# Last two layer norms of a graph network: centring by TensorE products, groups of four tiles, a store per group

### What is the reference?

```python
N, E, D = 3125, 100000, 128
x = layernorm(x + transformer_conv_2_layers(x, edges))          # untouched by the change
x = layernorm(x + mean_aggregate_linear(x, src, dst))           # untouched
x = layernorm(x + gine_3_layers(x, edges, edge_attr, weight))   # untouched

def L3(x, W, b, a, ln_w, ln_b, edge):                           # the stage of the change
    h = x @ W.T + b
    src, dst = edge[0], edge[1]
    z = (h @ a[:D])[src] + (h @ a[D:])[dst]
    edge_e = exp(-leaky_relu(z, 0.2))
    h_prime = segment_sum(edge_e[:, None] * h[dst], src, num_segments=N)
    mu = mean(h_prime, -1);  var = mean(square(h_prime - mu), -1)
    h_norm = (h_prime - mu) * rsqrt(var + 1e-5) * ln_w + ln_b
    return elu(h_norm)

x = layernorm(x + L3(x, ...))                                   # (x - mean) / sqrt(var + 1e-5), no weight
return x                                                        # (3125, 128) f32
```

### What does the change do?

The last tile of the attention aggregation is handled in five column pieces on VectorE, and TensorE's products of that tile wait for the piece that they read. After the aggregation, `turn_back` and `gat_nodes` are replaced by one block. TensorE multiplies each tile of the sum by the matrix I - 1/D, which turns and centres it at once; ScalarE squares the result by groups of four tiles, VectorE sums the squares. TensorE then multiplies each tile again, by the same matrix with its columns scaled by the norm's weight. VectorE applies the inverse deviation and the bias per tile, ELU and the residual per group (the exponential on ScalarE), and the group's mean; ScalarE squares with that mean as bias and sums in the same instruction. The last scaling is split: six tiles on ScalarE, nineteen on VectorE, and each group of four tiles has its own store. `QUADS` is the list of groups (0,4), (4,8), ..., (24,25); `BANKS` is 7, `NT` 25, `NP` 3200.

```diff
--- before.py
+++ after.py
@@ -1558,6 +1558,8 @@
 
         inv_deg = s12[:, 0:NT]
 
+        PIECES = [(0, 1024), (1024, 2048), (2048, 2560), (2560, 3072), (3072, NP)]
+
         def by_src(feat, attention, cin):
 
 
@@ -1663,16 +1665,22 @@
                             if n < 5:
                                 dve.wait_ge(cin[n], 16)
                             dve.wait_ge(cin[(n + 5) % R], 16 * ((n + 5) // R + 1))
-                            if attention:
+                            if attention and n < NT - 1:
                                 nc.vector.tensor_tensor(own, upto, own, ALU.subtract).then_inc(diff, 1)
                                 dve.wait_ge(e_ready, n + 1)
                                 dve.wait_ge(diff, n + 1)
                                 nc.vector.scalar_tensor_tensor(own, e_buf[n % 2], 3e38, own, ALU.min, ALU.mult).then_inc(own_ready, 1)
+                            elif attention:
+                                dve.wait_ge(e_ready, n + 1)
+                                for k, (lo, hi) in enumerate(PIECES):
+                                    nc.vector.tensor_tensor(own[:, lo:hi], upto[:, lo:hi], own[:, lo:hi], ALU.subtract).then_inc(diff, 1)
+                                    dve.wait_ge(diff, n + k + 1)
+                                    nc.vector.scalar_tensor_tensor(own[:, lo:hi], e_buf[n % 2][:, lo:hi], 3e38, own[:, lo:hi], ALU.min, ALU.mult).then_inc(own_ready, 1)
                             else:
                                 nc.vector.scalar_tensor_tensor(own, upto, 1.0, own, ALU.mult, ALU.subtract, accum_out=edges_of[:, n:n + 1]).then_inc(diff, 1)
                             if n in between:
                                 between[n]()
-                        dve.wait_ge(own_ready if attention else diff, NT)
+                        dve.wait_ge(own_ready if attention else diff, NT - 1 + len(PIECES) if attention else NT)
 
                     @block.scalar
                     def _(act):
@@ -1686,6 +1694,8 @@
                         for n in range(NT):
                             pe.wait_ge(own_ready if attention else diff, n + 1)
                             for lo in range(0, NP, 512):
+                                if attention and n == NT - 1:
+                                    pe.wait_ge(own_ready, n + 1 + [lo < hi for _, hi in PIECES].index(True))
                                 ins_ = nc.tensor.matmul(psum[:, lo:min(lo + 512, NP)], feat[:, n * D:(n + 1) * D], counts[n % R][:, lo:min(lo + 512, NP)],
                                                         start=n == 0, stop=True, skip_group_check=True)
                             ins_.then_inc(mm_done, 1)
@@ -1793,46 +1803,109 @@
                     link(nc.vector.tensor_scalar(steep, flat, -1.0, None, ALU.mult))
                     link(nc.vector.tensor_scalar(flat, flat, -0.2, None, ALU.mult))
         by_src(skip, True, gat_in)
-        turn_back(lambda to, of: nc.tensor.transpose(to, of, ident[:, :]),
-                  lambda t: nc.vector.tensor_reduce(small[:, 100 + t:101 + t], psum[:, t * D:(t + 1) * D], AX_X, ALU.add))
-
-        def gat_nodes(link, on_act):
-            ln_mean, ln_var, ln_inv, ln_tmp = (small[:, 100 + k * NT:100 + (k + 1) * NT] for k in range(4))
-            bc = lambda c: c.unsqueeze(2).to_broadcast([P, NT, D])
-            row = lambda r: r.unsqueeze(1).to_broadcast([P, NT, D])
-
-            def norm(src, dst, scratch, sqrt, summed=False):
-                if not summed:
-                    link(nc.vector.tensor_reduce(ln_mean, src, AX_X, ALU.add))
-                link(nc.vector.tensor_scalar(ln_mean, ln_mean, 1.0 / D, None, ALU.mult))
-                link(nc.vector.tensor_tensor(dst, src, bc(ln_mean), ALU.subtract))
-                link(nc.vector.tensor_tensor(scratch, dst, dst, ALU.mult))
-                link(nc.vector.tensor_reduce(ln_var, scratch, AX_X, ALU.add))
-                link(nc.vector.tensor_scalar(ln_var, ln_var, 1.0 / D, LN_EPS, ALU.mult, ALU.add))
-                sqrt(ln_var, ln_tmp)
-                link(nc.vector.reciprocal(ln_inv, ln_tmp))
-                link(nc.vector.tensor_tensor(dst, dst, bc(ln_inv), ALU.mult))
-
-            norm(psum[:, 0:NP].rearrange("p (t d) -> p t d", d=D), skip3, hh3, on_act(ACT.Sqrt), True)
-            link(nc.vector.tensor_tensor(skip3, skip3, row(lnwb[:, 0:D]), ALU.mult))
-            link(nc.vector.tensor_tensor(skip3, skip3, row(lnwb[:, D:]), ALU.add))
-
-            link(nc.vector.tensor_scalar(hh, skip[:, :], 0.0, None, ALU.min))
-            on_act(ACT.Exp)(hh, g_flat)
-            link(nc.vector.tensor_scalar(skip[:, :], skip[:, :], 0.0, -1.0, ALU.max, ALU.add))
-            link(nc.vector.tensor_tensor(skip[:, :], skip[:, :], g_flat, ALU.add))
-            link(nc.vector.tensor_tensor(hh3, skip3, x3, ALU.add))
-            norm(hh3, x3, skip3, on_act(ACT.Sqrt))
-        lv, lt = small[:, 100 + NT:100 + 2 * NT], small[:, 100 + 3 * NT:100 + 4 * NT]
-        node_math(gat_nodes, [(ACT.Sqrt, lv, lt, {}), (ACT.Exp, hh, g_flat, {}), (ACT.Sqrt, lv, lt, {})])
-
-        out_done = sem("out_done")
-        with nc.Block() as block:
-            @block.sync
-            def _(sp):
-                sp.dma_start(out.rearrange("(p t) d -> p (t d)", t=NT)[0:96, :], x[0:96, :]).then_inc(out_done, 16)
-                sp.dma_start(out.rearrange("(p t) d -> p (t d)", t=NT)[96:NODES_P, :], x[96:NODES_P, :]).then_inc(out_done, 16)
-                sp.wait_ge(out_done, 32)
+        elu_in, elu_out, grown = area(NPF, NPF), area(2 * NPF, NPF), area(3 * NPF, NPF)
+        elu_out3, grown3, elu_in3 = (t.rearrange("p (t d) -> p t d", d=D) for t in (elu_out, grown, elu_in))
+        centre_w, centre_lnw = area(4 * NPF + 256, D), area(4 * NPF + 512, D)
+        var1, inv1, var2, inv2, off2, mean2 = (small[:, 100 + k * NT:100 + (k + 1) * NT] for k in range(6))
+        lnw_row, lnb_row = lnwb[:, 0:D], lnwb[:, D:]
+        squares = area(5 * NPF, NPF)
+        squares_3 = squares.rearrange("p (t d) -> p t d", d=D)
+        ACT_SCALES = [t for t in range(NT) if t % 4 == 3]
+
+        with ExitStack() as ph:
+            step, lifted, weights, centred, squared1, vared, rooted, weighted, least, grew, summed, squared2, vared2, rooted2, off_ready, scaled_a, scaled_v, out_done = fresh(
+                ph, "final_step", "lifted", "final_weights", "centred", "squared1", "vared", "rooted", "weighted", "least", "grew", "summed",
+                "squared2", "vared2", "rooted2", "off_ready", "scaled_by_act", "scaled_by_dve", "out_done")
+            with nc.Block() as block:
+                @block.sync
+                def _(sp):
+                    rows = out.rearrange("(p t) d -> p t d", t=NT)
+                    for g, (lo, hi) in enumerate(QUADS):
+                        sp.wait_ge(scaled_v, sum(t < hi and t not in ACT_SCALES for t in range(NT)))
+                        later(sp, scaled_a, sum(t < hi for t in ACT_SCALES))
+                        sp.dma_start(rows[:, lo:hi, :], x3[0:NODES_P, lo:hi, :]).then_inc(out_done, 16)
+                    sp.wait_ge(out_done, 16 * len(QUADS))
+
+                @block.scalar
+                def _(act):
+                    for k in range(0, BANKS, 2):
+                        at = slice(512 * k, min(512 * (k + 1), NP))
+                        nc.scalar.copy(agg_T[:, at], psum[:, at]).then_inc(lifted, 1)
+                    for lo, hi in QUADS:
+                        act.wait_ge(centred, hi)
+                        nc.scalar.activation(squares[:, lo * D:hi * D], psum[:, lo * D:hi * D], ACT.Square).then_inc(squared1, 1)
+                    act.wait_ge(vared, 1)
+                    nc.scalar.activation(inv1, var1, ACT.Sqrt).then_inc(rooted, 1)
+                    for g in range(len(QUADS) + 1):
+                        if g < len(QUADS):
+                            lo, hi = QUADS[g]
+                            act.wait_ge(least, g + 1)
+                            nc.scalar.activation(elu_out[:, lo * D:hi * D], elu_in[:, lo * D:hi * D], ACT.Exp).then_inc(grew, 1)
+                        if g > 0:
+                            lo, hi = QUADS[g - 1]
+                            act.wait_ge(summed, g)
+                            for t in range(lo, hi):
+                                nc.scalar.activation(squares_3[:, t, :], grown3[:, t, :], ACT.Square, bias=mean2[:, t:t + 1], accum_out=var2[:, t:t + 1]).then_inc(squared2, 1)
+                    act.wait_ge(vared2, 1)
+                    nc.scalar.activation(inv2, var2, ACT.Sqrt).then_inc(rooted2, 1)
+                    act.wait_ge(off_ready, 1)
+                    for t in ACT_SCALES:
+                        nc.scalar.activation(x3[:, t, :], grown3[:, t, :], ACT.Identity, bias=off2[:, t:t + 1], scale=inv2[:, t:t + 1]).then_inc(scaled_a, 1)
+
+                @block.tensor
+                def _(pe):
+                    pe.wait_ge(lifted, BANKS)
+                    pe.wait_ge(weights, 2)
+                    for t in range(NT):
```

(49 more changed lines are left out.)

### Where does the old version spend its time?

One profiled execution on the slowest core, in us unless ns is written; L12 is line 12 of the kernel. 1 busy time (PEld: TensorE's weight loads), 2 busy tenths in 40 slices (PEclk: granted clock), 3 DMA queues, 4 the chain that ended last, 5 costly groups with the idle time before them and its releaser, 6 DMA issues. The chain is left out here.

```text
span 6346.8 us, 52449 instructions
## 1 busy us (share of the span) xinstructions
PE 3360.2 (53%) x14023; PEld 2071.7 (33%) x14023; DVE 4089.3 (64%) x5266; ACT 1541.6 (24%) x3229; POOL 4154.5 (65%) x4235
## 2 busy tenths in 40 slices
PE   4677777756777776863333334333333333333463
PEld 3555555555555555531111111111111111111221
DVE  5577777767777777755555554555554555555597
ACT  0222222212222221112222222222222222222221
POOL 0677777737777775247777766777775777777220
PEclk7677777776777776875556656555666655555686
DMA  0666666646676664653333332333332333333341
GB/s 22 191 197 195 194 202 196 189 123 186 197 202 194 194 198 139 253 152 106 106 106 105 104 100 86 106 106 106 106 106 83 105 106 106 106 106 105 135 161 56
DMA packets 541661, 877.91 MB, mean 138 GB/s; under 512 B 85269, under 2 KB 383617, under 8 KB 533198
## 3 DMA queue, kind: packets, MB, share of 16 engines
q0 software_dynamic: 167776, 479.21, 25.9%
q1 hardware_dynamic: 373608, 395.35, 19.4%
HBM read 553.75 MB, written 320.47 MB: 138 GB/s over the span
## 5 line engine op out<-in xcount | busy, mean ns | idle before, releaser
L1318 POOL DMA_INDIRECT big<-h_tab,big x2352 | 2219.5, 944 | 793.7 <-issue 793.7
L1364 PE MATMUL psum<-big 128*128 128x512 f32 x1176 | 1086.3, 1079 | 1779.5 <-ACT big L1341 1779.0
L586 POOL DMA_INDIRECT big<-kv_tab,big x1664 | 1647.1, 990 | 560.7 <-issue 497.9
L1401 DVE TENSOR_TENSOR psum<-psum,big 128x1024 f32<-128x1024 f32 x294 | 555.8, 1891 | 1337.3 <-DMA big<-h_tab,big 1337.3
L1364 PEld LDWEIGHTS psum<-big 128*128 128x128 f32 x1176 | 342.8, 322 | 2358.5 <-ACT big L1341 2055.1
L1335 ACT COPY big<-big 128x1024 f32<-128x1024 f32 x294 | 563.5, 1917 | 2097.0 <-DVE big L1384 2097.0
L757 PE MATMUL psum<-big 128*128 128x136 f32 x3328 | 699.5, 361 | 523.5 <-DVE big L804 324.7
L757 PEld LDWEIGHTS psum<-big 128*128 128x128 f32 x3328 | 598.9, 253 | 621.1 <-issue 594.2
L667 ACT COPY big<-psum 125x128 f32<-125x128 f32 x1408 | 376.5, 267 | 1407.3 <-PE psum L713 1330.4
L1384 DVE TENSOR_TENSOR_SCAN big<-big,psum 128x1024 f32<-128x1024 bf16 x294 | 669.5, 2277 | 0.1
L713 PE MATMUL psum<-big 128*128 128x128 bf16 x1408 | 567.2, 403 | 101.0 <-ACT big L667 56.0
(11 more groups left out here) (388 smaller groups left out, 3333.8 us busy)
## 6 DMA issues: line engine op xcount, KB each, us to landing
run_tab<-big SPq DMA_DIRECT2D x294, 512.0 KB, 2.7
snap_tab<-big SPq DMA_DIRECT2D x176, 448.0 KB
item_tab<-big SPq DMA_DIRECT2D x208, 272.0 KB
big<-loc_tab SPq DMA_DIRECT2D x104, 512.0 KB, 4.6
big<-h_tab,big POOLq DMA_INDIRECT x2352, 2.5
big<-kv_tab,big POOLq DMA_INDIRECT x1664, 3.4
snap_tab<-big SPq DMA_DIRECT2D x176, 52.0 KB
kv_tab<-big SPq DMA_DIRECT2D x12, 512.0 KB, 2.6
```

The source lines that it names most:

```text
L586: nc.gpsimd.indirect_dma_start(out=kv_ring[:, b % SLOTS, k, :], out_offset=None, in_=kv_tab, in_offset=bass.IndirectOffsetOnAxis(ap=src_it ...
L1318: nc.gpsimd.indirect_dma_start(out=got[j % RING][:, k * D:(k + 1) * D], out_offset=None, in_=h_tab, in_offset=bass.IndirectOffsetOnAxis(ap ...
L1364: ins_ = nc.tensor.matmul(bank[2 * (j % DEEP) + k][:, :], ea_T[j % DEEP], w_blocks[:, k * 512:(k + 1) * 512], start=True, stop=True)
L1401: nc.vector.tensor_tensor(by_feature(msg[j % DEEP]), by_feature(msg[j % DEEP]), got[j % RING].rearrange("p (t f) -> p f t", f=D), ALU.add) ...
```

### How long did it take before?

| | |
|---|---|
| measured time, median of 3 runs | 6348.25 us (6342.49 to 6349.04) |
| span of the profiled execution | 6346.8 us |
| time from the aggregation's last TensorE product to the end of the span | about 83 us |
| VectorE busy over the span | 4089.3 us (64%) |
| TensorE busy over the span | 3360.2 us (53%) |
| ScalarE busy over the span | 1541.6 us (24%) |
| ScalarE square with a running sum, 128x128, line 1192 | 390 ns each |
| ScalarE table load, three in the last stage, line 994 | 1283 ns each |

### What was predicted before the run?

VectorE's dependent chain was taken to bound the last 90 us. New arithmetic to 6306.5, about 3 us of store, 12.8 us of thin traffic and 1 us of clearing gave 6323.3; forecast 6325 us, range 6316 to 6337.

### Faster or slower?

Run time stayed within half a per cent, down by 0.36%.

| | before | changed |
|---|---|---|
| median | 6346.89 us (6342.47 to 6349.04, 5 runs) | 6321.28 us (6317.38 to 6328.10, 5 runs) |
| ratio, 95% interval | 1 | 0.9964 (0.9953 to 0.9974) |
| span of the profiled execution | 6346.8 us | 6326.3 us |
| first copy of the aggregated sum out of PSUM | 6263.9 | 6263.1 |
| last VectorE instruction ends | 6326.8 | 6312.3 |

The kernel is faster by 25.6 us in the medians, 16.5 to 29.8 us by the interval. The two profiled spans differ by 20.5 us: 0.7 us ahead of the first copy, 13.8 us in the arithmetic and 6.0 us in the store. The changed kernel's profiled execution was the longest of its five. The 5.1 us between the two differences are probably scatter in what runs ahead of the change; no profile of a shorter execution shows it.

The account below looks back on a forecast made before the run.

Parts of the forecast that it names:

- a group: VectorE, per group: four scale-and-adds, a minimum, three passes and a small one, 3.75 us; 6.25 times 23.5, to 6298.7.
- ScalarE was to stay hidden: ScalarE's work in the final block needs about 2.2 us per group and stays hidden behind VectorE's 3.75 us.
- Scaling 19 tiles: Last scaling on VectorE: 19 tiles at 0.283 us each, 5.4 us, ending at 6306.5.
- reloaded between exponential and square: Way to end slower: table reloads at each switch between exponential and square, +6 us; slower overall had chance 0.02.
- the load ahead of the last root: Before the last scaling: variance, table load, root and reciprocal together take 2.4 us.
- the price of the centring products: First TensorE products after the aggregation: 25 f32 products, each two passes of 0.124 us, 6.2 us in all.
- the first norm's scale: After products, squares, sums, root, table load and reciprocal: there at 6275.2, against 6283.8 before.
- a slower pace: Way to end slower: both product passes at the lower clock, +6 us; slower overall had chance 0.02.
- what closes the execution: End of the kernel: 12.8 us of thin traffic closed the execution before and was counted again after the change.
- one small piece of 3 us: Store after the last scaling: only one small piece left to send, about 3 us, against about 6 us before.
- 1 us of clearing: End of the kernel: more semaphores to clear, plus 1 us, from 6322.3 to 6323.3.
- The five pieces: Last aggregation tile: pieces gain about nothing, as TensorE works without a break on the last two tiles, 6250.92 to 6263.56.

Follow-up runs that it names:

- the kernel before with an even store: The kernel before with its two stores cut at node row 112 in place of 96 (112 and 13 rows): 6332.54 us, ratio 0.9982.

### Why the prediction came out as it did

**The outcome.** The kernel takes 6321.28 us, 25.6 us less; 6325 us with 6316 to 6337 had been forecast. The main cause is work taken off VectorE together with overlap: one serial VectorE chain of 62.9 us behind the aggregation became a block of 49.1 us in which TensorE, ScalarE and VectorE work on different groups of four tiles. With the same products and fused instructions but all 25 tiles as one group, that stretch took 68.7 us and the kernel 6345.12 us, no faster than the kernel before on the same chip (6344.90 us, ratio 1.0001). VectorE was then busy for only 30.9 us of it, against 57.3 us before the change. So taking passes from VectorE is no gain by itself: they moved to engines that VectorE then waited for. Nor could overlap alone have done it: with VectorE busy for 57.3 of 62.9 us, at most 5.6 us were to be had. The second part, 6.0 us in the profiles, is the store.

**What held.** In the stretch bound by VectorE, a group had been priced at 3.75 us from durations of like instructions elsewhere in the kernel; it took 3.74 us. ScalarE was to stay hidden at some 2.2 us per group. It did between groups; only behind the last one did VectorE wait for its squares, 1.07 us that the forecast had left out. Scaling 19 tiles was put at 5.4 us and took 4.95. No table was reloaded between exponential and square; the load ahead of the last root stood in the open, 1.28 us, as counted.

**The step that failed: the price of the centring products.** They were put at 6.2 us for 25 tiles, two passes each at the 0.124 us of a transpose. They took 12.15 us, and the first norm's scale, forecast for 6275.2, came at 6280.0. The forecast named the 12.2 us of an earlier product line of the same form, but counted a slower pace only as the effect of a low clock. The trace of before already spoke against that: in that earlier line 24 passes took 5.7 us at a granted clock of 0.70 and 28 passes took 6.2 us at 1.00 (passes cut by the edges of a stretch count in both), so the pace did not halve with the clock. What sets it is the weight load, TensorE's reading of the operand that it holds, whose 128 f32 columns lie 100 bytes apart. With adjacent columns and the same amount of work (the output is then a different one), a load fell from 335 to 192 ns and the 50 passes to 5.82 us; of the second products, all at a granted clock of 1.00 in both kernels, 50 passes fell from 12.08 to 5.75 us. That is the price that had been forecast, two transposes per product. The Trainium skill, "SBUF — State Buffer", section "Door 1: The DMA port swizzle", says of the on-chip memory SBUF that consecutive accesses within one 16-byte line run at full bandwidth and each crossing costs; the runs agree in direction, for engine reads with a step of 100 bytes. One thing stays open: the transposes of before loaded the same strided columns in 196 ns, 25 of them in 3.09 us at a granted clock of 1.00. They do follow the clock: at 0.64, in the kernel before with an even store, they took 4.68 us. Why a transpose is spared was not tried.

**The second step that failed: what closes the execution.** The 12.8 us of thin traffic (25 to 26 GB/s) at the end of the kernel before were taken for a fixed part of every execution. They were the second store, 29 node rows of 12.8 KB, at a DMA share of 0.06. Cutting the same store at 112 rows instead of 96 made the kernel before 12.4 us faster (6332.54 against 6344.90 us), and the stretch from the last VectorE instruction to the end fell from 20.0 to 7.7 us. That is more than the change's own 6.0 us of store gain. The Trainium skill, "DMA: Bandwidth & Descriptors", section "Why a DMA increments its semaphore by 16 and not by 1", gives the rule: the engines used are the largest number up to 16 that divides the slowest dimension of both sides, here the node rows. By it 96 rows get 16 engines, 29 get 1, and 125 get 5. The traces agree: shares of 0.83, 0.06 and 0.32. So the change replaced a one-engine tail with seven five-engine stores, which at about 115 GB/s still ran 14.0 us beyond the last scaling, where the forecast had one small piece of 3 us left to go. Cut into 112 and 13 rows, the same 2 KB pieces moved at 206 to 287 GB/s and the end came 5.6 us after the last scaling in the one execution profiled; the median of that kernel, at a ratio of 0.9964 to the kernel before, doesn't show the gain.

**How the two misses met.** The arithmetic was forecast to end at 6306.5 and ended at 6312.3, 5.8 us late. From there to the end 16.8 us had been counted (3 us of store, 12.8 us fixed, 1 us of clearing) and 14.0 us were needed. The misses have opposite signs; the sum was 3 us short of the profiled span and within 4 us of the median, closer than its terms deserved. That closeness was luck.

**The five pieces.** They were said to gain about nothing. That holds when TensorE's clock starts the last two tiles at the lower of its two levels, 1.2 GHz (in the kernel before, a granted clock of 0.50 from 6252 to 6254): 28 passes took 12.66 to 12.71 us in pieces and 12.64 to 12.71 us whole, without a gap. At a granted clock of 1.00 (2.4 GHz) TensorE waited 1.37 us for a whole last tile and not at all in pieces, 13.0 against 11.4 us from the end of the tile before's weights to the first copy. So they are worth 0 or about 1.6 us, by the clock, as single profiles show it.

**What stays open.** The stages ahead of the aggregation's end, which the change leaves alone, shift by several microseconds from run to run: the first copy came between 6254.6 and 6266.3 in the eight profiled executions. The medians therefore say little on parts of 6 to 8 us; those sizes rest on single profiles. With the old store put back the kernel's median was 10.9 us below before, while the tail of its profile had 13.8 us less arithmetic; the interval of 5 to 17 us covers both.

### What carries over to other kernels?

When a serial chain on one engine is spread over three, price the ungrouped form first: the moved passes cost their full time wherever the engine must wait for them, and only overlap turns them into a gain. For a store, look at the DMA share beside the rate: here long stretches at 1/16 and 5/16 meant that the row count divided badly. Both parts of a cut have to divide well: 96 is a multiple of 16, but it left 29 rows; moving the cut to row 112, with 13 rows left, cost no further DMA issue and gave 12.4 us. Before blaming the clock for a slow TensorE line, split that line by the granted clock; if the pace doesn't move with it, look at the step of the loaded operand.

### What did the runs show of the hardware?

- An f32 weight load of 128 columns with a step of 100 bytes took 335 ns, with adjacent columns 192 ns; a pass took 0.243 us and 0.116 us on average. The strided pace hardly changed with the granted clock: in the changed kernel 50 passes took 12.15 us at a mean of 0.86 and 12.08 us at 1.00. Transposes with the same strided columns did change: 25 took 3.09 us at 1.00 and 4.68 us at 0.64.
- A store of 29 rows ran at 25 to 26 GB/s, one of 125 rows at 113 GB/s, a pair of 112 and 13 rows at 206 to 287 GB/s with 2 KB pieces and 282 GB/s with 12.8 KB pieces.
- ScalarE's square with a running sum repeated every 0.385 us per 128 columns, and switching between exponential and square loaded no table.
